# A recurrent and mixture-of-experts kernel: the first two iterations written out, TensorE fills, gates and silu moved ahead of the gating, another order at the end

**Profile.** The page is one execution under the profiler, slowest core; times in us unless marked ns, Lnnn a source line. Parts: engine busy times, 40 slices in busy tenths (PEclk is TensorE's granted clock), DMA queues, the critical chain, the costliest instruction groups (busy, mean ns, idle before and its releaser), DMA issues.

```text
span 289.3 us, 9450 instructions; the slowest of 8 cores (284.0 to 289.3 us)
## 1 busy us (share of the span) xinstructions
PE 272.6 (94%) x2839; PEld 263.0 (91%) x2839; DVE 241.6 (84%) x1087; ACT 153.2 (53%) x612; POOL 188.2 (65%) x456
## 2 busy tenths in 40 slices
PE   7898799999999999999999999999999999999970
PEld 7778799999999999999999999999999999999750
DVE  4755753889899989999999999998999697978884
ACT  0655434556665565656655566666555666654200
POOL 3112544477677877697759776786679776757473
PEclk9995755999999999999999999999999999999997
DMA  5999300000000000000000000000000000000000
GB/s 129 316 350 331 128 0 1 3 2 1 3 11 0 14 3 4 7 5 9 3 12 1 11 3 10 3 12 2 9 3 8 6 2 14 0 11 5 9 11 18
DMA packets 4369, 10.67 MB, mean 37 GB/s; under 512 B 864, under 2 KB 2912, under 8 KB 3424
## 3 DMA queue, kind: packets, MB, share of 16 engines
q1 hardware_dynamic: 4320, 10.07, 11.0%
HBM read 9.02 MB, written 1.05 MB: 35 GB/s over the span
## 4 chain that ended last, share of the span: by engine, by line
PE 80%; DVE 10%; issue 3%; DMA 2%; POOL 1%; SPq 1%; ACT 1%; POOLq 0%; DVEq 0%
PE e_bank L1219 24%; PE chain_bank L1185 9%; PE chain_bank L1199 6%; PE t_bank L1099 4%; PE factor_bank L1162 4%; PE power_bank L1148 4%; PE factor_bank L1156 4%; PE power_bank L1137 4%; PE chain_bank L1193 3%; PE eighth_bank L1170 3%; DMA x_all<-x_rows 2%; PE gram_bank L1125 2%; PE gram_bank L1128 2%; PE gram_bank L1126 2%; DVE stats L766 2%
## 5 line engine op out<-in xcount | busy, mean ns | idle before, releaser
L390 POOL TENSOR_TENSOR pair<-prod 128x256 f32<-128x256 f32 x62 | 45.4, 733 | 36.2 <-DVE prod L840 35.1
L1219 PE MATMUL e_bank<-w_hi,xt_lo 128*128 128x256 f16 x256 | 66.7, 274 | 0.0
L1219 PE MATMUL e_bank<-w_hi,xt_hi 128*128 128x256 f16 x256 | 63.7, 276 | 0.1
L1219 PE MATMUL e_bank<-w_lo,xt_hi 128*128 128x256 f16 x256 | 63.5, 273 | 0.0
L372 POOL TENSOR_TENSOR xt_lo<-xt,xt_hi 128x256 f16<-128x256 f32 x63 | 42.3, 671 | 29.9 <-ACT xt L549 17.7
L543 ACT ACTIVATE xt_hi<-t_bank 128x256 f16<-128x256 f32 x63 | 24.2, 384 | 53.5 <-PE t_bank L1099 53.4
L1185 PE MATMUL chain_bank<-state_vr,xt 128*128 128x80 f32 x256 | 43.9, 271 | 1.5 <-DVE state_vr L831 1.5
L840 DVE TENSOR_TENSOR prod<-e_bank,gate 128x512 f32<-128x512 f32 x64 | 43.4, 677 | 0.2 <-issue 0.2
L1185 PEld LDWEIGHTS chain_bank<-state_vr,xt 128*128 128x128 f32 x256 | 39.5, 200 | 2.8 <-DVE state_vr L831 2.6
L536 ACT ACTIVATE xs<-x_all,shift,root 128x256 f32<-128x256 f32 x64 | 38.0, 596 | 0.0
L1199 PE MATMUL chain_bank<-err,xs 128*128 128x32 f32 x252 | 37.2, 245 | 0.0
(11 more groups left out here) (128 smaller groups left out, 815.8 us busy)
## 6 DMA issues: line engine op xcount, KB each, us to landing
x_all<-x_rows SPq DMA_DIRECT2D x7, 1024.0 KB, 17.9
out_rows<-z_sum SPq DMA_DIRECT2D x15, 64.0 KB, 1.7
x_all<-x_rows SPq DMA_DIRECT2D x2, 256.0 KB, 3.8
x_all<-x_rows SPq DMA_DIRECT2D x1, 512.0 KB, 7.2
w_raw<-experts SPq DMA_DIRECT2D x1, 512.0 KB, 7.9
state_raw<-state_t SPq DMA_DIRECT2D x1, 80.0 KB, 5.3
out_rows<-z_sum SPq DMA_DIRECT2D x2, 32.0 KB, 1.5
bias_eta<-bias SPq DMA_DIRECT2D x1, 24.5 KB, 4.3
```

The lines of the kernel that those rows point to most:

```text
L390: nc.gpsimd.tensor_tensor(pair[:, j % 3].rearrange("p e c -> p (e c)"), prod[:, j % 3, 0:half].rearrange("p e c -> p (e c)"), prod[:, j % ...
L1219: ins = nc.tensor.matmul(bank[:, own, :], x, w[:, own, :], start=(piece == 0), stop=(piece == PIECES - 1), skip_group_check=True)
```

**Starting point.**

| | us |
|---|---|
| median of 3 runs | 289.54 (288.63 to 290.46) |
| the profiled execution, its own time | 291.08 |
| its span, slowest core (core 4), granted TensorE clock 0.952 | 289.3 |
| cores 0, 1, 2, 5, 6: span, clock | 284.0 to 284.8, 0.974 to 0.981 |
| core 7: span, clock | 287.6, 0.963 |
| core 3: span, clock | 286.9, 0.962 |
| core 4, busy: PE / DVE / ACT / POOL | 272.6 / 241.6 / 153.2 / 188.2 |

**Computes.**

```python
def attn(x, W0, Wkv, bkv, eta):              # x is the normalized input, (8, 1024, 256)
    v = einsum('bsd,ed->bse', x, Wkv[d:, :]) + bkv[d:]
    scale = 2.0 / (b * d)
    def step(W, inp):
        xt, vt = inp
        y = xt @ W.T
        err = y - vt
        return (W - eta * scale * (err.T @ xt), y)
    return scan(step, W0, (xs, vs))

def ffn(tokens, router_w, router_b, expert_w):
    probs = softmax(tokens @ router_w.T + router_b)          # 16 experts
    top_p, top_i = top_k(probs, 6)
    top_p = top_p / (sum(top_p) + EPS)
    gate = zeros((T, 16)).at[arange(T)[:, None], top_i].add(top_p)
    out = sum over e of x @ expert_w[e] * gate[:, e:e + 1]
    return out / maximum(sum(gate), EPS) + EPS * sum(top_p)

xn = layernorm(x)
return x + attn(xn, ...) * silu(ffn(xn, ...))
```

**Change tried.** The loop starts at iteration 3 instead of 2, and iterations 1 and 2 are written out on every engine. Normalization groups at the start are smaller (2, 2, 4, 4, 4 chunks, then 8), three of them instead of two take their Newton steps on VectorE, and the loads of bias and state follow the third part of x. TensorE gets a fill matmul of 256 columns, before 128, between most steps of the written-out beginning, and in every slot of the loop for which no expert piece is there yet, before in every second. Experts run two pieces ahead instead of four. In an iteration that routes a group, the steps from `choose` to `gates`, and `silu`, stand ahead of `gate_experts`; `guesses` go to the end of the iteration, and GpSimd computes two of its five operations for later groups. GpSimd now multiplies the finished gates by `unscale` (`unscaled_gates`), before it was the selection. At the end, chunks 57 to 59 are folded twice and 62 and 63 once by GpSimd, and VectorE makes the last group's product and sum (`last_products`). ScalarE's list at the beginning is reordered accordingly; it is left out below.

```diff
 
 X_PARTS = [(0, 2), (2, 4), (4, 8)] + [(n, n + 8) for n in range(8, CHUNKS, 8)]
-NORM_GROUPS = [(0, 2), (2, 8)] + [(n, n + 8) for n in range(8, CHUNKS, 8)]
+NORM_GROUPS = [(0, 2), (2, 4), (4, 8), (8, 12), (12, 16)] + [(n, n + 8) for n in range(16, CHUNKS, 8)]
 NEWTON_STEPS = 3
 EARLY_OPS = 3 * NEWTON_STEPS
-EARLY_NORMS = 2
+EARLY_NORMS = 3
 NORM_GROUP_OF = [n for n, (a, b) in enumerate(NORM_GROUPS) for _ in range(a, b)]
 
...
 
 EXPERT_LAG, GATE_LAG = 5, 6
-DIRECT = CHUNKS - 2
-QUARTERED = CHUNKS - 7
+QUARTERED = CHUNKS - 4
 SUM_ITER = [j + GATE_LAG + 1 for j in range(CHUNKS)]
 SILU_ITER = [SUM_ITER[j] + 1 for j in GROUP_END]
-FIRST_ITER = 2
+FIRST_ITER = 3
 LAST_ITER = CHUNKS - 1
 OUT_ITER = [n + 2 for n in SILU_ITER]
 
-STATS_ITER = [1 if j < 16 else j // GROUP * GROUP - 14 + j % GROUP // 2 for j in range(CHUNKS)]
+STATS_ITER = [{12: 2, 13: 2, 14: 3, 15: 3, 16: 5, 17: 5, 18: 6, 19: 6}.get(j, j // GROUP * GROUP - 14 + j % GROUP // 2)
+              for j in range(CHUNKS)]
 
 
 X_RING = 8
...
 FULL_M = 72
-PIECES, AHEAD = 12, 4
+PIECES, AHEAD = 12, 2
 
...
                 sp.dma_start(x_all[:, a:b, :], x_in[:, a:b, :]).then_inc(x_loaded[n], 16)
-                if n == 1:
+                if n == 2:
                     sp.dma_start(bias_eta[:], bias_in.broadcast_to([P, VR + 1])).then_inc(small_loaded, 16)
                     sp.dma_start(state_raw[:], state_in).then_inc(small_loaded, 16)
-                if n == 2:
                     sp.dma_start(w_raw[:], expert_in).then_inc(w_loaded, 16)
             for g in range(GROUPS):
-                sp.wait_ge(out_ready, g + 1)
+                if g < G62:
+                    sp.wait_ge(out_ready, g + 1)
+                else:
+                    sp.wait_ge(last_out, 1)
                 sp.dma_start(out[:, of(g), :], result[:, of(g), :]).then_inc(stored, 16)
             sp.wait_ge(stored, 16 * GROUPS)
...
                 up = X_SCALE if i == NEWTON_STEPS - 1 else 1.0
                 if i == 0:
-                    pool.wait_ge(guess_step, GUESS * (n + 1))
+                    pool.wait_ge(mv_ready, NORM_GROUPS[n][1])
+                    nc.gpsimd.tensor_scalar(neg_half_v[:, c], mv[:, c, 1], LN_EPS, -0.5, ALU.add,
+                                            ALU.mult).then_inc(negatives, 1)
+                    nc.gpsimd.tensor_scalar(neg_mean[:, c], mv[:, c, 0], -1.0, None, ALU.mult).then_inc(negatives, 1)
+                    pool.wait_ge(guess_step, guess_count(n + 1))
                 else:
                     pool.wait_ge(newton, base)
                 nc.gpsimd.tensor_tensor(squared[:, i, c], root[i][:, c], root[i][:, c], ALU.mult).then_inc(newton, 1)
                 pool.wait_ge(newton, base + 1)
+                if i == 0:
+                    pool.wait_ge(negatives, 2 * (n - EARLY_NORMS + 1))
                 nc.gpsimd.tensor_tensor(scaled[:, i, c], squared[:, i, c], neg_half_v[:, c],
                                         ALU.mult).then_inc(newton, 1)
...
 
-            def unscaled_choice(g):
-                pool.wait_ge(route[g % G_RING], ROUTE * (g // G_RING) + 1)
-                if g >= G_RING:
-                    pool.wait_ge(gate_ready, g - G_RING + 1)
-                nc.gpsimd.tensor_tensor(sel_u[:, g % G_RING, 0:size(g)], sel[:, g % G_RING, 0:size(g)],
+            def unscaled_gates(g):
+                pool.wait_ge(gate_formed, g + 1)
+                nc.gpsimd.tensor_tensor(gate[:, of(g), :], gate_raw[:, g % G_RING, 0:size(g)],
                                         unscale[:].unsqueeze(1).broadcast_to([P, size(g), EXPERTS]),
-                                        ALU.mult).then_inc(sel_scaled, 1)
+                                        ALU.mult).then_inc(gate_ready, 1)
 
             def before_silu(g):
...
 
+            before_silu(G52)
+            readout(G52)
             shift_logits(G62)
-            unscaled_choice(G60)
+            unscaled_gates(G60)
             pairs(CHUNKS - 7)
-            readout(G52)
-            unscaled_choice(G62)
-            before_silu(G52)
-            pairs(CHUNKS - 6)
-            readout(G56)
+            quarters(CHUNKS - 7)
             product(G52)
             output(G52)
+            pairs(CHUNKS - 6)
+            quarters(CHUNKS - 6)
+            unscaled_gates(G62)
+            readout(G56)
             pairs(CHUNKS - 5)
+            quarters(CHUNKS - 5)
             readout(G60)
+            pairs(CHUNKS - 4)
             readout(G62)
-            pairs(CHUNKS - 4)
             pairs(CHUNKS - 3)
             before_silu(G56)
+            pairs(CHUNKS - 2)
             product(G56)
             output(G56)
+            pairs(CHUNKS - 1)
             before_silu(G60)
             product(G60)
             output(G60)
-            product(G62)
-            output(G62)
 
         @block.scalar
...
-                nc.vector.tensor_scalar(neg_half_v[:, c], mv[:, c, 1], LN_EPS, -0.5, ALU.add,
-                                        ALU.mult).then_inc(guess_step, 1)
-                nc.vector.tensor_scalar(neg_mean[:, c], mv[:, c, 0], -1.0, None, ALU.mult).then_inc(guess_step, 1)
-                dve.wait_ge(guess_step, base + 1)
+                if n < EARLY_NORMS:
+                    nc.vector.tensor_scalar(neg_half_v[:, c], mv[:, c, 1], LN_EPS, -0.5, ALU.add,
+                                            ALU.mult).then_inc(guess_step, 1)
+                    nc.vector.tensor_scalar(neg_mean[:, c], mv[:, c, 0], -1.0, None, ALU.mult).then_inc(guess_step, 1)
+                dve.wait_ge(guess_step, done + 1)
                 nc.vector.tensor_scalar(half_bits[:, c], vare[:, c].bitcast(INT32), 1, None,
                                         ALU.logical_shift_right).then_inc(guess_step, 1)
-                dve.wait_ge(guess_step, base + 4)
+                dve.wait_ge(guess_step, guess_count(n + 1) - 1)
                 nc.vector.tensor_scalar(root[0][:, c].bitcast(INT32), half_bits[:, c], -1.0, float(MAGIC), ALU.mult,
                                         ALU.add).then_inc(guess_step, 1)
...
                 dve.wait_ge(gate_ready, GROUP_OF[j] + 1)
                 if j >= 3:
-                    dve.wait_ge(paired if j < DIRECT + 3 else summed, j - 2)
+                    dve.wait_ge(paired, j - 2)
                 nc.vector.tensor_tensor(prod[:, j % 3], e_bank[j % E_BANKS][:],
                                         gate[:, j, :].unsqueeze(2).broadcast_to([P, EXPERTS, COLS]),
...
                     dve.wait_ge(quartered, j + 1)
                     terms = quad[:, j % 3]
-                elif j < DIRECT:
+                else:
                     dve.wait_ge(paired, j + 1)
                     terms = pair[:, j % 3]
-                else:
-                    dve.wait_ge(gated, j + 1)
-                    terms = prod[:, j % 3]
...
                                         factor[:, r, 0:n].unsqueeze(2).broadcast_to([P, n, EXPERTS]),
-                                        ALU.mult).then_inc(gate_ready, 1)
+                                        ALU.mult).then_inc(gate_formed, 1)
...
+
+            def last_products():
+
+                r, n = G62 % G_RING, size(G62)
+                dve.wait_ge(silu_ready, G62 + 1)
+                dve.wait_ge(y_ready, G62 + 1)
+                dve.wait_ge(out_ready, G62 - G_RING + 1)
+                nc.vector.tensor_tensor(sg[:, r, 0:n], silu2[:, r, 0:n], y[:, r, 0:n], ALU.mult).then_inc(last_product, 1)
+                dve.wait_ge(last_product, 1)
+                nc.vector.tensor_tensor(result[:, of(G62), :], sg[:, r, 0:n], x_all[:, of(G62), 0:COLS],
+                                        ALU.add).then_inc(last_out, 1)
 
...
             scaled_deviations(0)
+            for j in range(2, 4):
+                statistics(j)
+            for j in range(2, 4):
+                mean_and_variance(j)
+            guesses(1)
+            newton_op(1, 0)
+            newton_op(1, 1)
+            early_low()
+            newton_op(1, 2)
             scaled_masks()
-            for j in range(2, 8):
-                statistics(j)
-            early_low()
-            for j in range(2, 8):
-                mean_and_variance(j)
+            newton_op(1, 3)
+            newton_op(1, 4)
             masked_gram(0)
-            guesses(1)
+            for m in range(5, EARLY_OPS):
+                newton_op(1, m)
+            scaled_deviations(1)
             masked_gram(1)
-            for m in range(EARLY_OPS):
-                newton_op(1, m)
-                if m < 5:
-                    state_op(m)
-                if m == 5:
-                    second_factor(0)
-            scaled_deviations(1)
+            for m in range(5):
+                state_op(m)
+            statistics(4)
+            statistics(5)
+            second_factor(0)
+            statistics(6)
+            statistics(7)
             third_factor(0)
             residual(0)
+            for j in range(4, 8):
+                mean_and_variance(j)
             second_factor(1)
```

(281 more changed lines are left out.)

45 lines of the change are left out of this document (22 added, 23 removed).

**Outcome.** The edit saved 2.5% of the run time.

The kernel after takes 282.54 us, median of 4 runs (282.37 to 282.86), against 290.0 us before on the same chip. The ratio is 0.9749, 95% interval 0.9707 to 0.979: 2.5%, about 7.3 us. The profiled execution took 282.86 us, its slowest core (core 2) spans 281.1 us, its fastest 277.5; before they spanned 289.3 and 284.0.

The account below looks back on a forecast made before the run. TensorE's matmuls were taken to bound the steady loop at 3.80 us an iteration, with the change acting mainly ahead of it. 289.5 - 7.5 (beginning) - 0.9 (middle) - 0.7 (end) = 280.4 us, range 276.0 to 286.0.

Parts of the forecast that it names:

- 7.5 us in the beginning: First five error products: four steps take 25.4 us against 15.2 at steady pace; 7.5 of 10.2 us won on slowest core.
- 0.9 in the middle: Loop: 2.4 us saved around the guesses less 1.5 us lost to routing operations ahead of the gating, net 0.9.
- 0.7 at the end: End: two reductions of 1.01 us each become half as wide, about 0.8 us, less some waiting for GpSimd's pairs.
- that of the guesses: Loop: guesses behind the update and two operations on GpSimd save perhaps 0.4 us in each of 6 iterations, 2.4.
- the early gates: Loop: six dependent routing operations ahead of gating push the update back some 0.1 us in 15 iterations, 1.5 lost.
- The clock half: Beginning: TensorE fully busy at granted clock 0.51 from 35 to 50 us; doubled fills should keep it high on most cores.
- The order half: Beginning: VectorE does later chunks' statistics ahead of the masked product; new order normalizes chunks 2 and 3 early, update before statistics.

**Why the forecast of the time held, and which of its terms did not.**

The forecast was 280.4 us with a range of 276.0 to 286.0, as a sum of three gains: 7.5 us in the beginning, 0.9 in the middle, 0.7 at the end. Measured were 282.54 us, 7.3 us less than before. The direction and the size held, and the size in part by luck. On the slowest core of each profiled execution the beginning up to the seventh update gave 4.5 us instead of 7.5 (5.3 up to the ninth), the 54 iterations behind the ninth 3.2 instead of 0.9, and the end lost 0.3 instead of winning 0.7. The forecast gain of the beginning and that of the guesses were too large, and the early gates and the end had the wrong sign; the early gates won most of what the others lacked.

**Main cause.** The gain has two main parts: TensorE's clock on the slowest core, held by the fills, and a shorter loop from the gates ahead of the gating together with experts two pieces ahead. Added alone, the fills gave 4.4 of the 7.3 us. In the kernel before every core had a stretch at the low level (granted 0.5, 1.2 GHz) between 20 and 50 us; the trace has 6.8 us of it on three cores, 10.2 on two, 17.1 on two, and 23.9 us in two stretches on the slowest. The kernel's time is that of the slowest core. With the fills alone added to the kernel before, no core lost the clock there, six steps of the chain took 29.4 us on all eight cores instead of 29.8 to 35.8, and the kernel took 286.4 us, 4.4 us less than the kernel before beside it (ratio 0.9851). With the fills alone taken out of the kernel after, the slowest core had 20.5 us of low clock again, and the kernel took 286.1 us (ratio 0.9842 to the kernel before, against 0.9749 with them). That is 1.0%, less than the 1.5% that they gave when added alone, and about what the old routing order costs when it is put back into the kernel after (286.5 us, ratio 0.985). The slowest core without fills took 32.8 us for the six steps in the new order and 35.8 in the old one; whether the new order itself bears a low clock better or met a shorter one (20.5 against 23.9 us) is not shown. The Trainium skill says in "TensorE: Matmul & The Clock Gate", part 1 ("What's actually happening"), that the slow clock is the default state and that activity of the array releases it. The runs agree on the second half: what changed the granted clock between 35 and 50 us from 0.51 to 1.00 was more matmuls, with nothing else changed. On the slowest core before, TensorE was busy for all of these 15 us, and the clock came back only at 49.7 us.

**What a low clock costs depends on how long it lasts and what else is full.** On two cores of the kernel before the low clock began at the same time, at 31.1 and 31.3 us. Where it lasted 6.8 us, the third to fifth steps took 12.4 us, against 11.4 with the fills: 1.0 us lost. Where it lasted 17.1 us, they took 16.7: 5.2 us lost. Over all six steps the first lost only 0.4 us (29.8 against 29.4), as the fills themselves cost it 0.6 us in the first two. A likely reading is that a slow TensorE hides while VectorE's list sets the pace; once TensorE is busy all the time, at 0.51 from 35 to 50 us, each step takes 5.4 to 5.7 us instead of about 3.8.

**The order of the beginning.** The forecast put part of the loss of the beginning down to order, VectorE taking statistics ahead of the masked product, and 7.5 of 10.2 us as won back. The clock half is right. The order half was too large: with the clock held in both kernels, the written-out iterations save 0.4 us over six steps and 0.8 us over the next two. The long wait only moved. With the fills alone the steps were 4.6, 9.6, 4.3, 3.0, 4.1 and 3.8 us, after the change 4.1, 4.2, 6.9, 5.2, 4.9 and 3.6. Between 35 and 50 us VectorE is then busy for 13.9 of 15 us and GpSimd for 13.6, where the statistics, the scale of the weights, their high and low parts and the Newton steps all fall due: the work was reordered, not taken away. That this sets the fourth to sixth steps is read from the busy times; no run changed it alone. The slowest core also started the chain 2.3 us later than before (first update at 21.9 against 19.6 us), so that the beginning up to the seventh update gave it 4.5 us, not 7.5. Moving the loads of bias and state back gave 281.5 us, but with overlapping intervals; the first update of the latest core came at 20.0 to 21.0 us in three kernels with the early loads and at 21.6 to 22.7 us in five with the late ones, which points to the load order for about 1 us of it.

The forecast did not name that order, and it reaches the clock as well. The kernel after, core 2 and then core 1, by stretch (us, busy us of PE, PEld, DVE, ACT, POOL with instructions, granted clock, DMA share, GB/s):

```profile
10.20:13.60 3.40, 1.04 (x11) 0.91 (x12) 1.33 (x9) 0.12 (x1) 0.71 (x2) 0.98 1.01 312
13.60:17.00 3.40, 3.40 (x20) 3.40 (x21) 2.37 (x13) 2.34 (x5) 0.55 (x2) 0.51 0.99 333
...
10.20:13.60 3.40, 2.79 (x27) 2.37 (x25) 3.23 (x18) 2.19 (x5) 1.00 (x3) 1.00 1.02 335
```

On core 2 the state landed 9.6 us after its issue, at 12.24 us, and on core 1 after 6.4 us. The first masked product came 2.0 us later on core 2 (12.98 against 10.95 us). TensorE had been idle for most of the wait, and from 13.5 to 16.9 us its clock was low, ahead of the first of the added fills (19.1 us); from that product to the first update core 2 took 8.9 us and core 1 took 7.7. Just the three cores with such a stretch have spans of 280.9 to 281.1 us in the profiled execution, the others 277.5 to 279.2. So on the slowest core the clock was held for the chain's steps, and lost once ahead of them.

**The middle.** The forecast was 0.9 us: 2.4 won by moving the guesses behind the update, 1.5 lost by putting the gates ahead of the gating. The loop gave 3.2 us, and nearly the other way round. Putting the guesses back into the kernel after cost 0.7 us in 54 steps: before the change, too, the iteration behind (3.01 us) gave back what that of the guesses (4.96 us) had lost, which the forecast named but counted too low. Putting the old routing order back cost 3.9 us. So the early gates won time, and the step that failed is that the six dependent routing operations, once ahead of the gating, push the update back by 0.1 us in each routed iteration. It went by their number and not by their duration in either place. In the old order they ran while GpSimd folded the products just gated. The kernel before, core 4, VectorE's timeline (start us, us) in a routed iteration:

```profile
112.86 0.44 DVE L890 SCALAR_TENSOR_TENSOR denom<-sums 128x4 f32<-128x4 f32 x1
113.34 0.63 DVE L897 SCALAR_TENSOR_TENSOR bound<-denom,sums 128x4 f32<-128x4 f32 x1
114.00 0.18 DVE L903 RECIPROCAL factor<-bound 128x4 f32<-128x4 f32 x1
```

and GpSimd's at the same time:

```profile
112.56 0.73 POOL L390 TENSOR_TENSOR pair<-prod 128x256 f32<-128x256 f32 x1 [0.28 <-DVE prod L840]
113.28 0.67 POOL L372 TENSOR_TENSOR xt_lo<-xt,xt_hi 128x256 f16<-128x256 f32 x1
```

An operation on 4 elements takes 0.44 us and ends at 113.30, where the fold ends at 113.29; the next takes 0.63 us and ends at 113.97, where `xt_lo` ends at 113.95. The kernel after, core 2, VectorE's timeline:

```profile
105.97 0.16 DVE L910 SCALAR_TENSOR_TENSOR denom<-sums 128x4 f32<-128x4 f32 x1
106.17 0.16 DVE L917 SCALAR_TENSOR_TENSOR bound<-denom,sums 128x4 f32<-128x4 f32 x1
106.37 0.18 DVE L923 RECIPROCAL factor<-bound 128x4 f32<-128x4 f32 x1
```

and GpSimd's, which idles there, as the gates that it waits for and the products to fold come only behind these operations:

```profile
105.03 0.29 POOL L394 TENSOR_SCALAR_AFFINE_SELECT s<-m 128x128 f32<-128x128 f32 x1 [0.16 <-DVE m L820]
106.89 0.32 POOL L430 TENSOR_TENSOR gate<-gate_raw,unscale 128x64 f32<-128x64 f32 x1 [1.57 <-DVE gate_raw L940]
```

Both take 0.16 us: 0.75 us fewer on VectorE ahead of the update in a routed iteration, which went from 4.44 to 4.17 us. With the old routing order put back into the kernel after, the durations came back too: over 0.4 us for `denom` in 10 of 14 routed iterations and for `bound` in 12 of 14, on the core read. So the place sets them. That they are what shortened the step is read from the traces: of the 0.75 us, 0.27 reached it. All routed iterations between 60 and 262 us look alike, on two cores read in each kernel: before, 0.43 to 0.44 us (once 0.67) and 0.59 to 0.64 us, each ending 0.02 us behind an operation of GpSimd; after, 0.16 us for both (once 0.36), also in the 5 of 14 where GpSimd ran operations of 0.20 us on 8 elements beside them; the reciprocal 0.18 us in both kernels. The Trainium skill, "GPSIMD Engine Reference", section "Specifications", says that GpSimd's interfaces to SBUF are shared with VectorE, with contention from VectorE instructions in a 2-port performance mode or with two SBUF inputs. The rows agree: `denom` and `bound` have two SBUF inputs and were stretched, the reciprocal has one and was not, though GpSimd's second fold ran beside it from 113.91 us on.

One input alone does not spare an operation, though. In an iteration with guesses of the kernel before, core 4, two operations of the same kind on 8 elements, each with one input, differ by what GpSimd was at when they started:

```profile
121.57 0.16 DVE L777 TENSOR_SCALAR neg_half_v<-mv 128x8 f32<-128x8 f32 x1
121.64 0.43 DVE L779 TENSOR_SCALAR neg_mean<-mv 128x8 f32<-128x8 f32 x1
...
121.58 0.45 POOL L401 TENSOR_TENSOR quad<-pair 128x128 f32<-128x128 f32 x1
```

The first started 0.01 us ahead of GpSimd's fold and took 0.16 us, the second started during it and ended 0.03 us behind it. All six iterations with guesses between 55 and 262 us look so, and `vare` (0.37 to 0.38 us) and `root` (mostly 0.25) are stretched in them as well. All of these stand ahead of the update there.

**The two halves of that change need each other.** Gates ahead of the gating bring the gated products later in the routed iteration, and TensorE needs them to reuse an expert bank. With the experts four pieces ahead, as before the change, and the early gates, TensorE waited about 0.5 us for VectorE in each group of four, and the step rose from 3.785 to 3.928 us, 7.7 us over the loop. Two pieces ahead with the old order gave 3.857, no better than the 3.844 of the kernel before. The forecast didn't name this.

**The end.** Forecast was a gain of 0.7 us by narrower reductions. The stretch from the last update to the end grew from 18.4 to 18.7 us. The narrow reductions are there, 0.59 instead of 1.01 us, but VectorE waits twice for GpSimd's folds, where it waited once for 1.19 us before. The kernel after, core 2, VectorE's timeline with the idle time in brackets:

```profile
271.76 0.37 DVE L876 TENSOR_REDUCE z_sum<-quad 128x32 f32<-128x128 f32 x1 [1.30 <-POOL quad L415]
...
276.99 0.59 DVE L876 TENSOR_REDUCE z_sum<-pair 128x32 f32<-128x256 f32 x1 [1.29 <-POOL pair L404]
```

What cost more is that TensorE's last matmul ends 11.9 us behind the last update instead of 9.5. Its experts wait for gatings, which now stand behind the routing of the last groups. The waits of core 1 after between 262 and 276 us:

```profile
PEld e_bank L1279 <- DVE prod L865: 3.4, 5, 1.1
PE e_bank L1279 <- DVE prod L865: 2.0, 3, 0.8
```

The same view of this core before has neither line. What follows TensorE's end became 2.0 us shorter (8.9 to 6.9 us), what precedes it 2.4 us longer. No run changed the end alone, so that reading rests on the traces.

**What to carry to other kernels.**

With several cores, look at the granted clock of each: the slowest core of the launch sets the time, and fills that cost the chain 0.4 us are worth it where they keep one core out of 20 us at the low clock. A load on which everything waits can open a gap ahead of the fills in which the clock falls as well. Place small VectorE operations where GpSimd is idle, as ahead of the one whose result GpSimd itself waits for; before such a chain is called long or short, read the durations of its members at their place. When a consumer is moved later, check how early its producer asks for the buffer back, and change both together.

**What the runs showed of the hardware that was not expected.**

A VectorE operation on 4 elements per partition with two SBUF inputs took 0.16 us beside an idle GpSimd and 0.43 to 0.67 us where one of GpSimd's larger tensor operations was running (0.67 to 0.73 us each), and ended about 0.02 us behind it: the small operation in effect waited for the other engine's to finish. A reciprocal, with one input, took 0.18 us in both places. A `tensor_scalar` on 8 elements, also with one input, took 0.43 us where it started during a fold of GpSimd and 0.16 us where it started just ahead of it.

TensorE's granted clock differs between the cores of one launch of one program: in one execution of the kernel before it was low for 6.8 us on three cores and for 10.2 to 23.9 us on the others between 20 and 50 us.
